# A recommender tower on one core: one more table by one-hot products for all samples, Gram products in two runs, subtractions in halves

### What does this kernel compute?

```python
e = jnp.stack([tbl_0[ids[:, 0]], ..., tbl_25[ids[:, 25]]], axis=1)   # 512 x 26 x 128
combined = jnp.concatenate([dense[:, None, :], e], axis=1)          # 512 x 27 x 128
inter = jnp.einsum('bfd,bgd->bfg', combined, combined)
iu, ju = jnp.triu_indices(27, k=1)
z = jnp.concatenate([dense, inter[:, iu, ju]], axis=1)
h = jnp.concatenate([z, dense], axis=1)                             # 512 x 607
h = jnp.maximum(h @ W_top1 + b_top1, 0.0)                           # 512 x 512
h = jnp.maximum(h @ W_top2 + b_top2, 0.0)                           # 512 x 256
y = h @ W_top3
```

### Which lines change?

FIRST_TILE makes nine tables serve all tiles and two only tiles 2 and 3, so 64 gathers are left. The Gram products of a tile are made in two runs of 64 in place of four of 32 (GRAM_PARTS), and the three lists of stages are rewritten to fit. For every hot table but the first, each of VectorE's two subtractions of 1024 columns is made in two halves, and TensorE waits for each half alone.

```diff
--- before.py
+++ after.py
@@ -30,7 +30,7 @@
 QUADRANTS = 4
 QUADRANT_SAMPLES = P // QUADRANTS
 GRAM_COLS = QUADRANT_SAMPLES * FEATURE_PAD
-GRAM_PARTS = 4
+GRAM_PARTS = 2
 PART_SAMPLES = QUADRANT_SAMPLES // GRAM_PARTS
 
 
@@ -46,7 +46,7 @@
 HALF_COLS = SMALL_CHUNKS // 2 * D
 
 
-FIRST_TILE = [0] * 8 + [2] * 3
+FIRST_TILE = [0] * 9 + [2] * 2
 HOT = len(FIRST_TILE)
 TABLE_SLOTS = 10
 ACT_CHUNKS = [1] + [2] * (HOT - 1)
@@ -105,24 +105,23 @@
     ("hot", 2, 0), ("hot", 2, 1), ("hot", 2, 2), ("rows", 0, 1), ("hot", 3, 0), ("hot", 3, 1), ("hot", 3, 2),
     ("rows", 0, 2), ("hot", 4, 0), ("hot", 4, 1), ("hot", 4, 2), ("rows", 0, 3), ("hot", 5, 0), ("rows", 0, 4),
     ("hot", 5, 1), ("hot", 5, 2), ("rows", 1, 0), ("hot", 6, 0), ("hot", 6, 1), ("hot", 6, 2), ("rows", 1, 1),
-    ("hot", 7, 0), ("hot", 7, 1), ("hot", 7, 2), ("rows", 1, 2), ("hot", 8, 0),
-
-    ("gram", 0, 0), ("hot", 8, 1), ("gram", 0, 1), ("rows", 1, 3), ("gram", 0, 2), ("hot", 8, 2), ("gram", 0, 3),
-    ("hot", 9, 0), ("rows", 1, 4), ("hot", 9, 1),
-
-    ("gram", 1, 0), ("hot", 9, 2), ("gram", 1, 1), ("rows", 2, 0), ("gram", 1, 2), ("pairs", 0, 0), ("hot", 10, 0),
-    ("gram", 1, 3), ("layer1_open", 0, 0), ("layer1", 0, 0), ("layer1", 0, 1), ("rows", 2, 1), ("pairs", 1, 0), ("hot", 10, 1),
-    ("hot", 10, 2), ("layer2", 0, 0), ("layer2", 0, 1), ("rows", 2, 2), ("rows", 2, 3), ("layer1_open", 1, 0),
-    ("layer1", 1, 0),
-
-    ("gram", 2, 0), ("layer1", 1, 1), ("gram", 2, 1), ("layer2", 1, 0), ("gram", 2, 2), ("rows", 3, 0),
-    ("gram", 2, 3), ("layer2", 1, 1), ("rows", 3, 1), ("layer1_open", 2, 0), ("pairs", 2, 0), ("rows", 3, 2),
-    ("layer1", 2, 0), ("layer1", 2, 1), ("rows", 3, 3), ("layer1_dense", 3, 0), ("layer1_dense", 3, 1),
-    ("layer3_early", 0, 0),
-
-    ("gram", 3, 0), ("gram", 3, 1), ("layer2", 2, 0), ("gram", 3, 2), ("gram", 3, 3), ("layer2", 2, 1),
-    ("layer1_dense", 3, 2), ("layer3", 2, 0), ("pairs", 3, 0), ("layer1_dense", 3, 3), ("pairs", 3, 1),
-    ("layer1_pairs", 3, 0), ("layer1_pairs", 3, 1), ("layer1_pairs", 3, 2), ("layer2", 3, 0), ("layer3", 3, 0),
+    ("hot", 7, 0), ("hot", 7, 1), ("hot", 7, 2), ("rows", 1, 2),
+    ("hot", 8, 0), ("hot", 8, 1), ("hot", 8, 2), ("rows", 1, 3), ("hot", 9, 0),
+
+    ("gram", 0, 0), ("hot", 9, 1), ("hot", 9, 2), ("rows", 1, 4), ("gram", 0, 1), ("hot", 10, 0), ("rows", 2, 0),
+    ("hot", 10, 1),
+
+    ("gram", 1, 0), ("pairs", 0, 0), ("hot", 10, 2), ("layer1_open", 0, 0), ("layer1", 0, 0), ("gram", 1, 1),
+    ("layer1", 0, 1), ("rows", 2, 1), ("pairs", 1, 0), ("layer2", 0, 0), ("layer2", 0, 1), ("rows", 2, 2),
+    ("layer1_open", 1, 0), ("layer1", 1, 0), ("rows", 2, 3),
+
+    ("gram", 2, 0), ("layer1", 1, 1), ("rows", 3, 0), ("gram", 2, 1), ("layer2", 1, 0), ("layer2", 1, 1),
+    ("layer1_open", 2, 0), ("pairs", 2, 0), ("rows", 3, 1), ("layer1", 2, 0), ("layer1", 2, 1), ("rows", 3, 2),
+    ("rows", 3, 3), ("layer3_early", 0, 0),
+
+    ("gram", 3, 0), ("layer1_dense", 3, 0), ("layer1_dense", 3, 1), ("layer2", 2, 0), ("gram", 3, 1), ("layer2", 2, 1), ("layer1_dense", 3, 2), ("layer3", 2, 0),
+    ("pairs", 3, 0), ("layer1_dense", 3, 3), ("pairs", 3, 1), ("layer1_pairs", 3, 0), ("layer1_pairs", 3, 1),
+    ("layer1_pairs", 3, 2), ("layer2", 3, 0), ("layer3", 3, 0),
 ]
 
 ACT_ORDER = [
@@ -130,11 +129,11 @@
     ("rows", 0, 0), ("onehots", 3, 0), ("hot", 2, 0), ("rows", 0, 1), ("onehots", 4, 0), ("hot", 3, 0),
     ("rows", 0, 2), ("onehots", 5, 0), ("hot", 4, 0), ("rows", 0, 3), ("rows", 0, 4), ("onehots", 6, 0),
     ("hot", 5, 0), ("rows", 1, 0), ("onehots", 7, 0), ("hot", 6, 0), ("rows", 1, 1), ("onehots", 8, 0),
-    ("hot", 7, 0), ("rows", 1, 2), ("onehots", 9, 0), ("rows", 1, 3), ("hot", 8, 0), ("onehots", 10, 0),
-    ("rows", 1, 4), ("hot", 9, 0), ("rows", 2, 0), ("pairs", 0, 0), ("layer1", 0, 0),
-    ("rows", 2, 1), ("pairs", 1, 0), ("hot", 10, 0), ("layer2", 0, 0), ("rows", 2, 2),
-    ("rows", 2, 3), ("layer1", 1, 0), ("layer2", 1, 0), ("rows", 3, 0), ("layer2", 1, 1), ("rows", 3, 1),
-    ("pairs", 2, 0), ("rows", 3, 2), ("layer1", 2, 0), ("rows", 3, 3), ("layer2", 2, 0), ("layer2", 2, 1),
+    ("hot", 7, 0), ("rows", 1, 2), ("onehots", 9, 0),
+    ("hot", 8, 0), ("rows", 1, 3), ("onehots", 10, 0), ("rows", 1, 4), ("hot", 9, 0), ("rows", 2, 0), ("pairs", 0, 0),
+    ("hot", 10, 0), ("layer1", 0, 0), ("rows", 2, 1), ("pairs", 1, 0), ("layer2", 0, 0), ("rows", 2, 2),
+    ("layer1", 1, 0), ("rows", 2, 3), ("rows", 3, 0), ("layer2", 1, 0), ("layer2", 1, 1), ("pairs", 2, 0),
+    ("rows", 3, 1), ("layer1", 2, 0), ("rows", 3, 2), ("rows", 3, 3), ("layer2", 2, 0), ("layer2", 2, 1),
     ("pairs", 3, 0), ("pairs", 3, 1), ("layer1", 3, 0), ("layer2", 3, 0),
 ]
 
@@ -142,10 +141,10 @@
     ("onehots", 0, 0), ("split", 0, 0), ("onehots", 1, 0), ("split", 1, 0), ("onehots", 2, 0), ("split", 2, 0),
     ("onehots", 3, 0), ("split", 3, 0), ("onehots", 4, 0), ("split", 4, 0), ("onehots", 5, 0), ("split", 5, 0),
     ("onehots", 6, 0), ("split", 6, 0), ("onehots", 7, 0), ("split", 7, 0), ("w1_sum", 0, 0), ("onehots", 8, 0),
-    ("split", 8, 0), ("onehots", 9, 0), ("split", 9, 0), ("onehots", 10, 0), ("square", 0, 0), ("split", 10, 0),
-    ("square", 1, 0), ("layer1", 0, 0), ("layer2", 0, 1), ("layer1", 1, 0), ("square", 2, 0), ("layer1", 2, 0),
-    ("layer3_early", 0, 0), ("square", 3, 0), ("square", 3, 1), ("layer3", 2, 0), ("layer1", 3, 0), ("layer2", 3, 1),
-    ("layer3", 3, 0),
+    ("split", 8, 0), ("onehots", 9, 0), ("split", 9, 0), ("onehots", 10, 0),
+    ("split", 10, 0), ("square", 0, 0), ("square", 1, 0),
+    ("layer1", 0, 0), ("layer2", 0, 1), ("layer1", 1, 0), ("square", 2, 0), ("layer1", 2, 0), ("layer3_early", 0, 0),
+    ("square", 3, 0), ("square", 3, 1), ("layer3", 2, 0), ("layer1", 3, 0), ("layer2", 3, 1), ("layer3", 3, 0),
 ]
 
 
@@ -450,11 +449,11 @@
                                 pe.wait_ge(half_in[h], 16)
                             else:
                                 pe.wait_ge((half_rest_ready, half_low_ready)[limb - 1], h + 1)
-                        elif k >= 1 and c == 0:
-                            if limb == 0:
-                                pe.wait_ge(table_in[k], 16)
-                            else:
-                                pe.wait_ge((rest_ready, low_ready)[limb - 1], k)
+                        elif k >= 1 and limb == 0 and c == 0:
+                            pe.wait_ge(table_in[k], 16)
+                        elif k >= 1 and limb >= 1 and c % (SMALL_CHUNKS // 2) == 0:
+                            h = c // (SMALL_CHUNKS // 2)
+                            pe.wait_ge((rest_ready, low_ready)[limb - 1], 2 * (k - 1) + h + 1)
                         if limb == 0 and c < dve_chunks(k):
                             pe.wait_ge(onehot_by_dve, onehots_by_dve(k) + c + 1)
                         elif limb == 0:
@@ -652,9 +651,13 @@
                     dve.wait_ge(table_in[k], 16)
                     if k >= 2:
                         dve.wait_ge(onehot_used, SMALL_CHUNKS * (k - 1))
-                    dve.tensor_tensor(rest_of(k), raw_of(k), upper_half(raw_of(k)), ALU.subtract).then_inc(rest_ready, 1)
-                    dve.wait_ge(rest_ready, k)
-                    dve.tensor_tensor(low_of(k), rest_of(k), upper_half(rest_of(k)), ALU.subtract).then_inc(low_ready, 1)
+                    for h in range(2):
+                        dve.tensor_tensor(half(rest_of(k), h), half(raw_of(k), h), half(upper_half(raw_of(k)), h),
+                                          ALU.subtract).then_inc(rest_ready, 1)
+                    for h in range(2):
+                        dve.wait_ge(rest_ready, 2 * (k - 1) + h + 1)
+                        dve.tensor_tensor(half(low_of(k), h), half(rest_of(k), h), half(upper_half(rest_of(k)), h),
+                                          ALU.subtract).then_inc(low_ready, 1)
                 elif name == "w1_sum":
                     dve.wait_ge(weights_in, 6 * 16)
                     dve.tensor_tensor(w1_dense[:, 0, :], w1_dense[:, 0, :], w1_dense[:, 1, :], ALU.add)\
```

### What did one profiled run look like?

How to read it: one execution, slowest core, us unless ns; L and a number is a source line. 1 busy time by engine, 2 the same in 40 slices (tenths; PEclk the granted TensorE clock), 3 DMA queues, 4 the chain that set the end, 5 groups by cost and what they waited for, 6 DMA issues and landing times.

```text
span 107.0 us, 3630 instructions
## 1 busy us (share of the span) xinstructions
PE 100.2 (94%) x1586; PEld 71.0 (66%) x1586; DVE 58.0 (54%) x120; ACT 55.5 (52%) x93; POOL 67.1 (63%) x75
## 2 busy tenths in 40 slices
PE   6799999999999999999998879999999999979992
PEld 6544454545445454546877658999998978867981
DVE  0899999996949497939336910620001510407022
ACT  5574989595956988665748051243421362211230
POOL 3777777787778787777777777777777772000000
DMA  2998868788799344353622122112121212000000
GB/s 84 281 343 317 239 251 211 284 229 323 190 376 263 123 132 168 119 178 58 224 67 54 51 55 55 49 55 72 51 55 49 55 49 55 0 6 6 0 0 0
DMA packets 6867, 13.85 MB, mean 129 GB/s; under 512 B 2369, under 2 KB 3141, under 8 KB 6852
## 3 DMA queue, kind: packets, MB, share of 16 engines
q1 hardware_dynamic: 4596, 9.29, 25.7%
q0 software_dynamic: 2112, 4.33, 14.3%
q10 hardware_dynamic: 144, 0.01, 0.1%
HBM read 13.62 MB, written 0.00 MB: 127 GB/s over the span
## 4 chain that ended last, share of the span: by engine, by line
POOL 60%; issue 20%; PE 12%; DMA 4%; POOLq 1%; ACT 0%; DVE 0%
POOL rows L404 60%; DMA rows<-table,index 3%; PE gram_ps L483 2%; DMA index<-ids 2%; PE feat_ps L539 2%; PE hot_ps L430 1%; POOLq L166 1%; PE gram_ps L559 1%; PE act_ps L532 1%; PE dve_ps L532 1%; PE dve_ps L430 1%; PE act_ps L430 1%; PE act_ps L551 0%; PE feat_ps L471 0%; PE feat_ps L492 0%
## 5 line engine op out<-in xcount | busy, mean ns | idle before, releaser
L404 POOL DMA_INDIRECT rows<-table,index x66 | 66.2, 1003 | 21.2 <-issue 19.8
L639 DVE TENSOR_SCALAR onehot<-ids_row,row_of 128x512 bf16<-128x512 int16 (+1 forms) x67 | 19.4, 360 | 11.1 <-PE hot_ps L462 9.1
L462 PE MATMUL hot_ps<-onehot,table_hot 128*128 128x512 bf16 (+1 forms) x88 | 18.4, 350 | 0.7 <-issue 0.7
L588 ACT ACTIVATE feat<-hot_ps 128x512 f32<-128x512 f32 (+1 forms) x11 | 11.6, 1053 | 14.2 <-PE hot_ps L462 14.2
L462 PE MATMUL hot_ps<-onehot,table_low 128*128 128x512 bf16 (+1 forms) x88 | 18.3, 350 | 0.0
L462 PE MATMUL hot_ps<-onehot,table_rest 128*128 128x512 bf16 (+1 forms) x88 | 18.2, 350 | 0.0
L597 ACT ACTIVATE feat<-feat_ps 128x512 f32<-128x512 f32 (+2 forms) x18 | 11.9, 665 | 7.9 <-PE feat_ps L471 7.9
L483 PE MATMUL gram_ps<-feat 128*32 128x27 f32 x1024 | 13.4, 195 | 2.5 <-issue 2.4
L483 PEld LDWEIGHTS gram_ps<-feat 128*32 128x32 f32 x1024 | 11.3, 110 | 5.5 <-issue 4.6
L578 ACT ACTIVATE distance<-ids_row,minus_row 128x512 f32<-128x512 int16 (+1 forms) x21 | 13.7, 652 | 2.3 <-DMA ids_row<-ids_hot 2.0
L462 PEld LDWEIGHTS hot_ps<-onehot,table_low 128*128 128x128 bf16 x88 | 8.4, 98 | 7.9
(11 more groups left out here) (53 smaller groups left out, 73.9 us busy)
## 6 DMA issues: line engine op xcount, KB each, us to landing
table_hot<-table_padded SPq DMA_DIRECT2D x10, 512.0 KB, 3.9
rows<-table,index POOLq DMA_INDIRECT x66, 3.3
w_pairs<-w_top_by_pair SPq DMA_DIRECT2D x1, 702.0 KB
table_hot<-table_padded SPq DMA_DIRECT2D x2, 256.0 KB, 3.7
ids_row<-ids_hot SPq DMA_DIRECT2D x1, 512.0 KB, 4.8
w_dense<-w_top_by_pair SPq DMA_DIRECT2D x1, 512.0 KB
w_sb<-w_top SPq DMA_DIRECT2D x1, 512.0 KB
ids_row<-ids_hot SPq DMA_DIRECT2D x1, 384.0 KB, 5.1
```

The source lines that it names most:

```text
L404: pool.indirect_dma_start(out=rows[:, row_slot[t] + gathers[t].index(i), :], out_offset=None, in_=tables[i], in_offset=bass.IndirectOffset ...
L462: last = pe.matmul(bank, words[:, D * c:D * (c + 1)], onehot_of(k, c), start=(limb == 0 and c == 0), stop=(limb == LIMBS - 1 and c == SMAL ...
L588: act.activation(feature_slot(1 + len(gathered) + late_first().index(k), FIRST_TILE[k]), by_tile(hot_bank(k)), ACT.Copy).then_inc(hot_copi ...
L639: dve.tensor_scalar(onehot_of(k, c), ids_of(k), row_of[:, c:c + 1], None, ALU.is_equal)\
```

### What were the times without the change?

| what | value |
|---|---|
| time, median of 3 runs | 110.78 us (110.76 to 110.90) |
| profiled execution, its own time | 108.83 us |
| its span in the trace | 107.0 us |
| TensorE busy, products | 100.2 us (94%) |
| GpSimd busy | 67.1 us (63%) |
| VectorE busy | 58.0 us (54%) |
| ScalarE busy | 55.5 us (52%) |
| granted TensorE clock | 1.00 in every stretch of 10 us |
| 66 gathers: busy and issue idle before them | 66.2 and 19.8 us |
| TensorE idle before Gram products, put down to issue | 2.4 us in 4 pieces |
| VectorE subtraction of 1024 columns | 1218 and 1225 ns, 10 of each |

### What did the forecast say?

TensorE's own work, no longer the gathers, was to set the end: +2.6 (ninth table) - 0.2 (transposes) - 1.0 (gather waits) - 0.6 (Gram runs) = +0.8 us, giving 111.5 us, range 109.9 to 113.0.

### Faster or slower?

New time over old: 1.0149, so slower.

The kernel after takes 111.59 us (median of 20 executions, 110.18 to 112.26), the kernel before 110.93 us beside it (108.74 to 113.56). The ratio is 1.0149, with a 95% interval of 1.0106 to 1.0192: slower by 1.5%, some 1.6 us. The ratio counts only executions within 1.5% of the fastest of their kernel, 13 of the 20 after but 6 of the 20 before, whose times scatter more widely upwards; the medians of all 20 lie 0.7 us (0.6%) apart.

The account below looks back on a forecast made before the run.

Parts of the forecast that it names:

- term of +2.6 us: Ninth table on TensorE: its 24 products, made for 512 samples in place of 256, add 2.6 us.
- the waits for gathers, -1.0 us: TensorE between 85 and 91 us: short waits for the last gathers vanish, giving back 1.0 us in all.
- Gram in two runs, -0.6 us: Gram product in tiles 0 to 2: six runs fewer give TensorE some 0.6 us, after more waiting for instructions.
- neither moves the end much: Halved subtractions: VectorE pays 0.4 us per table, TensorE starts a limb half a microsecond sooner; the end hardly moves.
- The sum's +0.8 us: Whole kernel: +2.6 - 0.2 (two transposes fewer) - 1.0 - 0.6 = +0.8 us.
- two credits of together 1.6 us: TensorE's savings: 1.0 us from waits for the last gathers and 0.6 us from fewer Gram runs.

Follow-up runs that it names:

- halves alone: The kernel before with VectorE's subtractions of 1024 columns made in two halves and nothing else; 109.08 us, ratio 0.9869 (0.9781 to 0.9957).
- both waits filled: The kernel after with tile 2's last transposes and tile 3's dense products moved earlier, as in the kernel before; 110.88 us, ratio 1.0165 to the kernel before.

### Why was the prediction right in direction and time, and off in its sum?

The forecast was 111.5 us, slower by 0.8 us, because TensorE, already busy 94% of the span, gets 2.6 us more work and the gathers no longer set the end. The median is 111.59 us: 0.7 us above the median before, while the ratio of 1.0149 makes the loss nearer 1.6 us.

**Main cause, shown.** The ninth table is multiplied for all 512 samples. Its three limbs take 5.18 us in place of three times 0.87. With the table put back to two tiles and all else of the change kept, TensorE's time from the ninth table to its end fell from 57.40 to 55.10 us (55.07 before), and the ratio to the kernel before from 1.015 to 0.995. With the 64 gathers kept and only those products made narrow it was 0.996. So the term of +2.6 us stood, and nearly all of it reached the end, because TensorE's own work sets the end: the chain that ended last, 60% gathers before, is 94% TensorE after. The Trainium skill (TensorE: Matmul & The Clock Gate, Back-to-back issue gap) gives an isolated gap of 262 cycles for 256 columns and 518 for 512 at 2.4 GHz, 109 and 216 ns. This trace agrees: eight products take 0.87 and 1.73 us, at a granted clock of 1.00. The same section of the Trainium skill gives 131 ns for 512 columns in a sustained stream. That is not seen here: in the stream of the wide tables, 39.5 us from the second to the ninth, eight such products keep to 1.73 us, 216 ns each.

**Too large: the waits for gathers, -1.0 us.** The forecast read the gaps in TensorE's sequence between 85 and 91 us as waits for gathers; the timeline has three there, of 0.31, 0.37 and 0.40 us. With two gathers left out of the kernel before, only the last came back (0.40 us): the first waits for VectorE's pairs, and the layer behind the second started no sooner (87.39 against 87.37 us), now held by ScalarE's copy of the pairs. In all, TensorE's way from the third tile's Gram products to the last transposes got 0.45 us shorter, and the time 0.8% (0.1 to 1.5%). Under the new order no gain shows: with the ninth table's products for two tiles alone, the ratios with 66 and with 64 gathers are 0.995 and 0.996. So two steps failed: to count every gap as one for gathers, and to credit waits of the old order to a kernel with a new one. The last two groups of transposes now stand together behind a layer, and by then the rows are there in either case.

**Near in size, by another way, and cancelled: Gram in two runs, -0.6 us.** The forecast took 0.1 us off for each end of a run and allowed for more waiting for instructions inside the longer runs. With four runs put back the trace was 0.74 us longer, but 0.46 us of that is more pausing inside runs, and only 0.28 us is left for the six runs themselves. These are single traces, whose pauses differ by some 0.7 us, so this term is not measured well. Against it, the new order lets TensorE stand 1.04 and 0.47 us in front of two Gram runs, until ScalarE has placed rows transposed just before; the forecast did not look for that. Filling both gave back only 0.42 us, since a pause inside a later run grew from 0.40 to 1.34 us. With the ninth table put back to two tiles, the new order, the two runs and the halves together come to +0.03 us in the trace (55.10 against 55.07). The idle time in the two traces shows why: 2.40 us of pauses inside Gram runs and 0.24 us for gathers became 0.64 us of pauses and 1.97 us of waits for ScalarE and VectorE (1.04, 0.47 and twice 0.23).

**Halved subtractions.** The forecast of "neither moves the end much" holds in the traces: TensorE needs 39.54 us from the second table to the ninth with halves alone and without. VectorE pays 1.2 us for ten tables (25.7 against 24.5 us busy), not 4: the records of halves overlap, so that 20 of 0.68 us keep it busy for 12.8 us. But the halves alone took 109.08 us, a ratio of 0.987 (0.978 to 0.996). The profiled execution of the kernel before was one of its fastest, so if the halves cut a delay of its usual executions, these traces can't show it. That stays open, and with it part of why the ratio is smaller than the traces' difference.

So the main cost was right, and that the time came out within 0.1 us is luck in part. The sum's +0.8 us lies near the difference of the medians (111.59 - 110.93 = 0.7 us), which the widely scattered times before make small, but below the 1.6 us of the ratio and the 2.3 us between the traces. In the traces the two credits of together 1.6 us did not reach the end.

### What carries over to other kernels?

Work moved from a second engine to the one that was already busy throughout cost nearly its full time here, and what the second engine gave back was only the waits that nothing else would have caused as well, 0.45 us for two gathers of 1.25 us each. A gap ahead of gathered rows is not yet a wait that counts: look at what holds the next entry. A wait belongs to an order: when the order is rewritten, waits have to be looked for afresh, above all where a product follows closely on the transposes whose copy it needs. One profiled execution is one draw; steps counted from a landmark inside the trace compare better than spans.

### What did the runs show of the hardware that was not expected?

The start differs from execution to execution. In the eight profiled ones, one of each kernel and all with the same order up to there, TensorE began the second table between 9.73 us (halves alone) and 11.98 us (narrow products), and from there to the ninth it always took 39.4 to 39.5 us. In some traces it waited up to 1.11 us for the second half of the first table's load.

Inside runs of small Gram products TensorE pauses for 0.2 to 1.3 us, which the profile puts down to issue; no wait of the program stands there. In the last tile the second half of the Gram products resumes after its pause 4.0 to 4.6 us after the first half began, whatever comes between, so time saved ahead of it was mostly lost in it. The Trainium skill (Runtime: NRT & Kernel Launch, Instruction fetch mechanics) states that instructions are fetched in blocks of 16 KiB during execution, mostly hidden. The page of the profile has 12 packets and 0.20 MB in the instruction queue, which fits the size. The traces tie the pauses to them, though not every packet has a pause: in the eight traces there are 17 pauses inside Gram runs, of 0.18 to 1.34 us, and each ends 1.26 to 1.49 us after a packet of that queue has ended. In the kernel after, for instance, a packet moves from 96.17 to 97.22 and TensorE resumes at 98.63; with both waits filled it moves from 95.63 to 97.03 and TensorE resumes at 98.38, though it had come to the run 1.19 us sooner. So these pauses are very likely waits for instructions that are not hidden; no run changed the instructions to try it.

A run of 128 Gram instructions took 1.73 to 1.91 us in the first three tiles and 1.21 us in the last (94.53 to 95.74), in the trace of the kernel after; the cause was not tried.
